# One graph-network kernel: the scatter's one-hots made in quarters, and the first attention's opening rearranged

## What was changed

Two places are rewritten.

*In the scatter loop* the destination one-hots and the weighted one-hots of the round after next are made in four parts of 256 columns, one part for each group: the destination part between clear and fold, the weighted part behind the fold. The copy `touched` is gone. PE's waits for one-hots are asked for each group instead of each round. ACT widens the first round's source one-hots ahead of the first six score copies instead of behind them. The last four value products of PE move from their rounds to behind the last group.

*In the first attention* two of the four `BD` tiles are copied out by ACT, and each `row_least` of head 0 waits for its own `BD` tile. The `AD` turns move from ahead of the heads into heads 2 to 5, and DVE copies them out instead of ACT. POOL's eight sums of the input rows wait for all 32 `row_least`. The two degree sums on DVE move from head 1 to head 6.

```diff
     for b in range(NB):
-        add("BD", (b,), "D")
-    for b in range(NB):
-        add("AD", (b,), "A")
+        add("BD", (b,), "AD"[b % 2])
     for h in range(H):
         for b in range(NB):
             add("PT", (h, b), "AD"[b % 2])
+        if 2 <= h < 2 + NB:
+            add("AD", (h - 2,), "D")
...
             pool.wait_ge(loads["be20"], 16)
+            pool.wait_ge(row_max, H * NB)
             for b in range(NB):
                 resid(RB[:, b, :], X[:, b, :], "bo0")
...
-            for c in range(AHEAD):
-                for name in beside_scatter()[c]:
-                    take_beside(name)
             act.wait_ge(base_ready, 1)
             wide = act.value_load(wide_i[0:1, 0:1], min_val=0, max_val=1)
             with act.If(wide < 1):
                 widen(0, src_hot_of(0), src_hot_at(0), None)
+                for c in range(AHEAD):
+                    for name in beside_scatter()[c]:
+                        take_beside(name)
...
+            def dst_part(c, q):
+                keys = column_key[:, c * CH + 2 * q:c * CH + 2 * q + 2]
+                dve.tensor_tensor(dst_hot[:, c % 2, q, :, :], iota_2[:, :, :],
+                                  keys.rearrange("p (n j) -> p n j", n=1).broadcast_to([P, P, 2]),
+                                  ALU.is_equal).then_inc(dst_hot_ready, 1)
+
+            def weight_part(c, q):
+                weights = last_weight[:, c * CH + 2 * q:c * CH + 2 * q + 2]
+                dve.wait_ge(dst_hot_ready, c * GI + q + 1)
+                dve.tensor_tensor(weight_hot[:, c % 2, q, :, :], dst_hot[:, c % 2, q, :, :],
+                                  weights.rearrange("p (n j) -> p n j", n=1).broadcast_to([P, P, 2]),
                                   ALU.mult).then_inc(weight_hot_ready, 1)
...
                             base = window_start(word, (q + 1) % GI)
-                            dve.tensor_copy(touched[:, g + q:g + q + 1], zero_row[:, bass.ds(base, 1)])
-                        if more and q == GI - 2:
-                            dve.wait_ge(group_full, g + GI)
-                            if c + 2 >= EARLY:
-                                src_hots(c % 2, chunk(lo_key, c + 2))
-                        if more and q == GI - 1:
-                            weight_hots(c % 2, chunk(last_weight, c + 2), c + 3)
+                        if more:
+                            dst_part(c + 2, q)
+                        if more and q == GI - 1 and c + 2 >= EARLY:
+                            src_hots(c % 2, chunk(lo_key, c + 2))
                         fold(g + q, q, win)
-                        if more and q == GI - 2:
-                            dst_hots(c % 2, chunk(column_key, c + 2))
+                        if more:
+                            weight_part(c + 2, q)
...
             for b in range(NB):
+                if b % 2:
+                    wait_full(dve, ("BD", b))
+                    dve.tensor_copy(B_DS[:, b, :], bank_of(("BD", b))[:, :]).then_inc(dve_emptied, 1)
+                wait_emptied(dve, ("BD", b))
                 row_least(0, b)
...
                     for q in range(GI):
+                        hots(c + 1, c * GI + q + 1)
                         group(c * GI + q, q, c % 2, src_hot_of(c))
                         if q == 1 and c + AHEAD < NI:
                             beside(c + AHEAD)
+                    if c < NI - NB:
+                        value_pass(c)
+                for c in range(NI - NB, NI):
                     value_pass(c)
...
-            pe.wait_ge(count_built, 1)
-            for b in range(NB):
-                turn(("AD", b), lambda k: cols(A_SD, k, b))
-
-
-            pe.wait_ge(values_ready, NB)
+
             for h in range(H + 1):
...
+                if 2 <= h < 2 + NB:
+                    pe.wait_ge(count_built, 1)
+                    turn(("AD", h - 2), lambda k: cols(A_SD, k, h - 2))
```

More of the change, by code:

```diff
@@ L202, in gnn_program @@
         eps = sb("eps", [P, 1])
-        zero_row = sb("zero_row", [1, N], BF16)
-        touched = sb("touched", [1, NG], BF16)
         st = sb("st", [P, STAT_SLOTS, 8])
@@ L617, in take_value @@
             def take_value(c):
-                if c % NB == NB - 1:
+                if c >= 0 and c % NB == NB - 1:
                     evac(("V", c // NB), VB[:, c // NB, :])
@@ L641, in _ @@
             with act.Else():
-                for c in range(NI):
+                for c in range(-AHEAD, NI):
                     for name in beside_scatter()[c + AHEAD] if c + AHEAD < NI else ():
@@ L650, in _ @@
                             take_counts(w * NG + i * GI + q, q)
-            for b in range(NB):
-                evac(("AD", b), A_DS[:, b, :])
+            for b in range(0, NB, 2):
+                evac(("BD", b), B_DS[:, b, :])
             def exp0(h, b):
@@ L852, in dst_hots @@
             def dst_hots(slot_, keys):
-                hot(dst_hot[:, slot_, :, :, :], keys).then_inc(dst_hot_ready, 1)
+                hot(dst_hot[:, slot_, :, :, :], keys).then_inc(dst_hot_ready, GI)
             def weight_hots(slot_, weights, count):
-                dve.wait_ge(dst_hot_ready, count)
+                dve.wait_ge(dst_hot_ready, count * GI)
                 dve.tensor_tensor(weight_hot[:, slot_, :, :, :], dst_hot[:, slot_, :, :, :],
                                   weights.rearrange("p (q n j) -> p q n j", n=1, j=2).broadcast_to([P, GI, P, 2]),
+                                  ALU.mult).then_inc(weight_hot_ready, GI)
+            def dst_part(c, q):
[8 more added lines that the diff above has]
+                                  weights.rearrange("p (n j) -> p n j", n=1).broadcast_to([P, P, 2]),
                                   ALU.mult).then_inc(weight_hot_ready, 1)
@@ L957, in _ @@
             dve.engine_nop().then_inc(bias_built, 1)
-            for b in range(NB):
-                wait_full(dve, ("BD", b))
-                dve.tensor_copy(B_DS[:, b, :], bank_of(("BD", b))[:, :]).then_inc(dve_emptied, 1)
-            dve.wait_ge(dve_emptied, EMPTIED[("BD", NB - 1)][1])
             def row_least(h, b):
@@ L1291, in beside, with hots @@
                                      start=True, stop=True).then_inc(ring_full, 1)
-            def hots(count, weights):
-                pe.wait_ge(src_wide_ready, count)
-                pe.wait_ge(weight_hot_ready, weights)
+            def hots(wide_count, count):
+                pe.wait_ge(src_wide_ready, wide_count)
+                pe.wait_ge(dst_hot_ready, count)
+                pe.wait_ge(weight_hot_ready, count)
             def group(g, q, slot_, hot_):
@@ L1322, in _ @@
                     pe.wait_ge(*src_hot_at(c))
-                    pe.wait_ge(dst_hot_ready, c + 1)
-                    hots(c + 1, c + 1)
                     for q in range(GI):
+                        hots(c + 1, c * GI + q + 1)
                         group(c * GI + q, q, c % 2, src_hot_of(c))
@@ L1337, in _ @@
                         pe.wait_ge(src_hot_ready, w * NI + (i + 1))
-                        pe.wait_ge(dst_hot_ready, w * NI + (i + 3))
-                        hots(w * NI + (i + 1), w * NI + (i + 3))
+                        hots(w * NI + (i + 1), w * NI * GI + (i + 3) * GI)
                         for q in range(GI):
@@ L1358, in _ @@
                     continue
+                if 2 <= h < 2 + NB:
+                    pe.wait_ge(count_built, 1)
+                    turn(("AD", h - 2), lambda k: cols(A_SD, k, h - 2))
                 g = h - 1
+                if g == 0:
+                    pe.wait_ge(values_ready, NB)
                 wait_emptied(pe, ("PT", g, NB - 2))
```

13 lines of the change are left out of this document (7 added, 6 removed).

## The program it belongs to

```python
x = _layernorm(x + L0(x, edge_index, edge_weight, ...))   # attention with an additive bias per edge
x = _layernorm(x + L1(x, ..., edge_index))                # mean over neighbours
x = _layernorm(x + L2(x, edge_index, ...))                # attention masked by the adjacency
x = _layernorm(x + L3(x, edge_index, W, b))               # mean over neighbours, linear
```

```python
bias = jnp.full((n, n), NEG); bias = bias.at[diag, diag].set(0.0)
bias = bias.at[dst, src].set(edge_weight)
scores = jnp.einsum('hnd,hmd->hnm', q, k) / np.sqrt(HEAD_DIM) + bias[None]
attn = jax.nn.softmax(scores, axis=-1)
out = jnp.einsum('hnm,hmd->hnd', attn, v)     # 8 heads of 64 features
```

## The kernel as it stood

| | |
|---|---|
| profiled execution | 536.35 us |
| its span on the chip, first to last instruction | 534.6 us |
| median of three runs | 536.93 us (534.65 to 538.97) |
| busy share of the span | PE 88%, DVE 61%, ACT 34%, POOL 30% |
| scatter rounds, first clear to end of last fold | 73.17 to 156.1 us |
| first attention, first `BD` turn to first product by `wo` | 156.49 to 217.11 us |
| everything behind it | 217.11 to 534.6 us |

### One profiled run, no edit

One profiled execution on the slowest core, in us unless ns is written; L12 is line 12 of the kernel. 1 busy time (PEld: TensorE's weight loads), 2 busy tenths in 40 slices (PEclk: granted clock), 3 DMA queues, 4 the chain that ended last, 5 costly groups with the idle time before them and its releaser, 6 DMA issues.

```text
span 534.6 us, 6742 instructions
## 1 busy us (share of the span) xinstructions
PE 472.6 (88%) x2153; PEld 281.0 (53%) x2153; DVE 326.1 (61%) x630; ACT 183.4 (34%) x354; POOL 161.6 (30%) x162
## 2 busy tenths in 40 slices
PE   6769989998786999998999999759788799998995
PEld 3422246565564999543444444446554588443442
DVE  7968958888879973479415200369998800168115
ACT  1258566665427583211111112223342132002010
POOL 5449025554368100041201700155552500003000
PEclk9888989999888799999999999888999899999999
DMA  8700000000016003562220020000001200000002
GB/s 281 227 0 0 1 1 2 2 1 2 1 68 250 1 1 95 222 211 104 63 75 0 0 80 0 0 1 1 1 0 56 103 0 1 0 0 0 2 0 78
DMA packets 13601, 25.80 MB, mean 48 GB/s; under 512 B 896, under 2 KB 1280, under 8 KB 13568
## 3 DMA queue, kind: packets, MB, share of 16 engines
q1 hardware_dynamic: 13568, 25.38, 13.8%
HBM read 24.33 MB, written 1.05 MB: 47 GB/s over the span
## 4 chain that ended last, share of the span: by engine, by line
PE 61%; DVE 31%; issue 3%; ACT 3%; DVEq 1%; DMA 0%; ACTq 0%
PE ring L1198 31%; PE banks L1365 6%; PE ring L1204 4%; PE banks L1306 4%; DVE G L1149 3%; DVE G L1143 3%; DVE G L1160 3%; PE banks L1465 3%; DVE HH L868 3%; PE ring L1465 3%; DVE RB L857 2%; DVE G L966 2%; PE ring L1277 2%; PE ring L1449 2%; PE ring L1313 2%
## 5 line engine op out<-in xcount | busy, mean ns | idle before, releaser
L1198 PE MATMUL ring<-G,WA 128*128 128x512 f32 x160 | 70.2, 594 | 3.1 <-ACT WA L564 2.5
L473 POOL TENSOR_TENSOR A_SD<-A_SD,HH 128x128 f32 x64 | 39.0, 609 | 63.3 <-ACT HH L624 54.2
L503 POOL TENSOR_TENSOR RB<-X,vec 128x512 f32<-128x512 f32 x16 | 22.8, 1432 | 111.6 <-DVE X L1040 110.2
L1198 PEld LDWEIGHTS ring<-G,WA 128*128 128x128 f32 x160 | 29.8, 190 | 38.4 <-issue 35.7
L1306 PE MATMUL banks<-RB,WB 128*128 128x128 f32 x256 | 44.5, 300 | 0.0
L1044 DVE TENSOR_TENSOR HH<-ring,RB 128x512 f32<-128x512 f32 x14 | 9.6, 685 | 54.9 <-PE ring L1198 54.9
L1143 DVE TENSOR_REDUCE G<-ring 128x256 f32<-128x2048 f32 x8 | 18.3, 2292 | 36.9 <-PE ring L1449 36.7
L578 ACT ACTIVATE sd<-mv,eps 128x1 f32<-128x1 f32 x32 | 9.5, 296 | 86.8 <-DVE mv L1020 86.8
L564 ACT ACTIVATE WA<-ring 128x512 f32<-128x512 f32 x42 | 24.1, 591 | 38.6 <-PE ring L1204 38.6
L1306 PEld LDWEIGHTS banks<-RB,WB 128*128 128x128 f32 x256 | 36.3, 202 | 0.0
L536 POOL TENSOR_TENSOR G<-G 128x1024 f32<-128x1024 f32 x7 | 16.5, 2353 | 61.2 <-ACT G L700 43.8
(11 more groups left out here) (194 smaller groups left out, 928.3 us busy)
## 6 DMA issues: line engine op xcount, KB each, us to landing
WA<-in_wqkv SPq DMA_DIRECT2D x2, 1024.0 KB, 8.0
WB<-in_wo SPq DMA_DIRECT2D x2, 1024.0 KB, 6.4
WC<-in_w SPq DMA_DIRECT2D x2, 1024.0 KB, 7.6
G<-in_w SPq DMA_DIRECT2D x1, 2048.0 KB, 11.5
G<-in_w SPq DMA_DIRECT2D x2, 1024.0 KB, 6.6
WA<-in_xT SPq DMA_DIRECT2D x4, 256.0 KB, 4.3
WA<-in_wqkv SPq DMA_DIRECT2D x4, 256.0 KB, 4.5
vec<-in_g SPq DMA_DIRECT2D x4, 256.0 KB, 7.8
```

The source lines that it names most:

```text
L473: pool.tensor_tensor(win, win, cnt_g[:, q, :, :], ALU.add).then_inc(group_added, 1)
L503: pool.tensor_tensor(out_, x_, vec[:, slot[vector], :], ALU.add).then_inc(resid_ready, 1)
L1198: last = nc.tensor.matmul(t[:, :], lhs(k), rhs_(k), start=(k == 0), stop=(k == n_k - 1))
```

## A guess before measuring

DVE was taken to bound the scatter loop, PE's floor close below. From the profiled 536.35 us the terms summed to -9.4, giving 526.95, forecast as 527.0; own range 523 to 531 (chance 0.45), wider range 520 to 537.

## On the chip

New time over old: 0.9744, so faster.

The changed kernel takes **523.41 us** (median of four runs, 521.94 to 523.80), where the kernel before takes 536.54; the ratio is 0.9744, 95% interval [0.9703, 0.9786]. The forecast was 527.0 us. The profiled execution takes 521.94 us, its span 519.9.

The account below looks back on a forecast made before the run.

Parts of the forecast that it names:

- start and round 0: Loop start: early widening brings the first clear forward, -2.0 us, and shortens round 0 from 6.97 to 5.2, -1.8; together -3.8.
- rounds 1 to 9: Scatter loop: one-hots in quarters bring a round from 5.14 to 4.75 us, collisions of 0.53 included; -3.5 us.
- rounds 10 to 15: Loop's end: four rounds with a source one-hot 21.4 us, two without one-hots 7.3; 28.7 instead of 29.75, -1.0.
- last value products: Between loop and attention: four value products ahead of `BD` start it about 1.0 us behind the last fold, not 0.4; +0.6.
- opening: First `BD` turn to first value product: 12.0 us instead of 16.0, `row_least` short again; -4.0, bounds 10.5 and 14.
- `AD` in the heads: Heads of the attention: four `AD` turns of 0.48 us each stand in PE's gapless stretch; +1.9 us.
- clock: Attention's opening: granted clock falls again, first products run at 0.50 as before, last turn 0.4 us longer; +0.4.
- the clock stays up: Rival, opening: value products fill PE's pause ahead of `BD`, saving 3.25 us and the 0.4; 523.4 us, chance 0.18.
- the collisions ate: Rival, scatter loop: collisions with POOL's additions keep rounds at about 5.14 us; +5.1, 532.1 us, chance 0.22.
- the opening gained: Rival, opening: gains little, as POOL's value-bias sums replace its input sums beside `row_least`; 531 us, chance 0.07.
- Small parts cost their whole length: Rival, DVE in each group: nothing overlaps, a round takes 5.8 us; +14.7, 541.7 us, chance 0.08.
- the forecast's 6.1 us: Scatter loop: estimated round if each of four additions cost its whole 0.46 us, by the skill's blocking rule.

Follow-up runs that it names:

- copies_first: The changed kernel with ACT's first widening put back behind the six score copies; 524.36 us, ratio 0.9796 to the kernel before.
- whole_hots: The changed kernel with destination and weighted one-hots made for the whole round at their old places, still without `touched`; 528.83 us, ratio 0.9892.
- no_adds: The changed kernel with POOL's count additions cut to one column of 32, counts left out of the result; 519.01 us, ratio 0.9640.
- touched_back: The changed kernel with `touched` and its zero row put back between each clear and destination part; 526.46 us, ratio 0.9775.
- src_early_touched: src_early with `touched` put in for the groups of rounds 14 and 15 alone; 523.00 us, ratio 0.9749.
- values_in: The changed kernel with the last four value products back in their rounds 12 to 15; 523.17 us, ratio 0.9721.
- no_sum_wait: The changed kernel without POOL's wait for all `row_least` ahead of its input sums; 530.47 us, ratio 0.9896.
- ad_ahead: The changed kernel with the four `AD` turns directly behind `BD` and their copies on ACT ahead of the exponentials; 524.04 us, ratio 0.9784.
- src_early: The changed kernel with the source one-hot of rounds 10 to 13 made behind group 2's weighted part; 518.77 us, repeated at 519.75 us.
- attn_only: The kernel before with only the attention half of the change, scatter loop as before; 526.58 us, ratio 0.9837.
- loop_only: The kernel before with only the scatter half of the change, attention as before; 528.03 us, ratio 0.9849.

## Review

### Why the prediction was right, and where its terms were off

The forecast was 3.6 us too high, and the range held the time. The loop gave less than forecast and the granted clock gave more. Without the clock's 4.1 us in the heads and the 2.4 us outside the rewritten stages the time would be some 528 us (an estimate, 536.35 - 8.2), still in the range; so the range held by the mechanisms, and that the time came out below 527 is the clock's doing, which was not forecast. By its own steps, in us between the first score tile and the first output product:

| term | forecast | measured | shown by |
|---|---|---|---|
| start and round 0 | -3.8 | -3.9 | copies_first, +3.05 |
| rounds 1 to 9 | -3.5 | -2.2 | whole_hots, no_adds, touched_back |
| rounds 10 to 15 | -1.0 | +0.2 | whole_hots, src_early_touched |
| last value products | +0.6 | 0.0 | values_in |
| opening | -4.0 | -4.2 | no_sum_wait, ad_ahead; the `BD` split not alone |
| `AD` in the heads | +1.9 | +1.9 | ad_ahead |
| clock | +0.4 | -4.1 | not isolated |
| sum | -9.4 | -12.3 | |

- **Right in mechanism and size**: the widening's place, POOL's wait (without it the opening is 15.39), and the cost of `AD` in the heads. The collisions' mechanism was right too, but a round lost half of what was forecast.
- **Rounds 1 to 9**: the durations were right (0.28 and 0.41 where no addition runs), and so was the overlap: where the arithmetic does not hold the clear, it starts 0.34 us behind the weighted part (`touched_back`), for which I had put 0.33. Three sizes were off. The address arithmetic that moved behind the wait was priced at its two listed lengths, 0.09; it costs 0.16, since from fold to clear pass 0.64 with a part in the gap and 0.65 without one (`whole_hots`), instead of 0.48. A group without collisions so takes 1.05, not 0.98, which makes 0.21 in groups 0 to 2. Group 3 took 1.48 without the additions, not 1.28: the table word leaves DVE idle for 0.37 in most rounds, which I had put at 0.30, and once for 0.72. And the collisions cost 0.26 a round, not 0.53. Together 4.22 + 0.21 + 0.20 + 0.26 = 4.89, against the 4.75 forecast.
- **Rounds 10 to 15**: the source one-hot was priced nearly right (5.57 - 4.89 = 0.68 a round, against 0.60). Rounds 10 to 13 miss by 0.87 us, of which 4 x 0.14 is the miss of rounds 1 to 9 again. Rounds 14 and 15 took 7.70, not 7.3, by the same term: 0.65 from fold to clear, and with `touched` in them they take 6.91. What the forecast did not see is what the one-hot's place could cover (`src_early`).
- **Clock**: I had the first value products at 6.93 us and they took 3.86. From the first value product to the first output product the kernel before takes 44.61 us and `ad_ahead`, with `AD` ahead as well, 40.48; this 4.1 is put down to the clock. The rival "the clock stays up" gave 523.4, the measured time; but its cause, the value products ahead of `BD`, is refuted twice (`attn_only`, `values_in`), and the turns did run at the low clock. The return of the clock went with the shorter opening: with 14 us or more the first products take 6.93 (before, `loop_only`, `no_sum_wait`), with less they take 3.7 to 4.3 in ten traces of eleven. `touched_back` (12.09, and 6.93) is the exception, and there is one trace of each; what decides it stays open.
- **The other rivals**: the collisions ate 0.26 of a round, not the loop's gain; the opening gained what was forecast. "Small parts cost their whole length" is refuted: parts overlap what follows by 0.07 to 0.08. For that rival spoke the Trainium skill, page "VectorE: DVE Perf Modes", section on the TRN2 errata (latency is paid for each small tile). The trace agrees that small tiles cost more, since four destination parts occupy 4 x 0.20 = 0.80 us where the whole one-hot occupied 0.60; the whole 0.28 of a part is not paid.
- **How a collision goes**: in the changed kernel 39 one-hots began with more than 0.13 us of an addition left, and each took longer by that rest less 0.13, to 0.01 us (the part at 100.77 had 0.42 left and took 0.29 longer, the one at 100.04 had 0.32 left and took 0.20 longer). The 31 that began ahead of an addition took no longer. The rule of the Trainium skill, page "SBUF — State Buffer", section "Who interferes with whom", is that the ports which DVE shares with GpSimd are an exclusive lock and that the order of issue decides who is blocked. The trace agrees, but for the constant 0.13: an addition costs at most 0.33, not the whole 0.46 of the forecast's 6.1 us.

### What to carry to other kernels

An instruction that is cut into parts and moved between a clear and a fold pays by the gap that it fills, not by its length; so list what hid something in that gap before (here address arithmetic behind `touched`, and the table word behind a long one-hot). A long wait is no cause until another engine is found idle behind it: ACT's 2 us in rounds 10 to 13 cost nothing. Compare stages, not totals: the same instructions behind the first output product took 314.1 to 318.6 us. A sum on another engine that reads the same memory is worth delaying if it more than doubles what the critical engine does (`row_least` took 1.74 instead of 0.68 us).

### What the runs showed of the hardware

**The granted clock decides more than most of these edits.** Behind the first output product all kernels run the same instructions, and that stage takes 314.1 to 318.6 us. The six shortest (314.1 to 314.4 us) have a mean granted clock of 0.99 in it; `before` has 0.98 and 317.5 us, `src_early_touched` 0.97 and 318.6 us. Windows of 10 us of the same stage, `src_early` first and then `src_early_touched`, whose first output products are at 202.2 and 202.1 us (PEclk is the third column from the right):

```profile
232.00:242.00 10.00, 7.52 (x25) 3.64 (x24) 8.80 (x20) 2.63 (x7) 2.42 (x2) 1.00 0.31 107
342.00:352.00 10.00, 5.88 (x42) 4.24 (x43) 9.76 (x6) 2.83 (x4) 6.11 (x5) 1.00 0.00 0
```

```profile
232.00:242.00 10.00, 7.52 (x21) 3.49 (x19) 7.12 (x18) 2.64 (x7) 1.26 (x1) 0.83 0.30 105
342.00:352.00 10.00, 6.98 (x27) 5.14 (x26) 8.49 (x5) 2.63 (x3) 6.41 (x5) 0.66 0.00 0
```

Between 232 and 235 PE waits 2.48 us for the same copy of ACT in both. Behind it the first eight products take 3.70 us in the one and 5.40 in the other, and the whole stage is 4.3 us apart. So a difference of 1% between such kernels needs the stages beside the total.

**A register load shows as "issue".** Group 3's word load leaves DVE idle for 0.25 to 0.72 us in rounds 1 to 9, with the additions and without them (3.5 and 3.6 us over the nine rounds): it is not contention with POOL's additions, and it is more than what the rounds lost to these (2.3 us). A long instruction ahead of the clear covers it: in rounds 10 to 13 of `src_early` the idle time is gone.
